# Another order of steps in two dense stages, and Pool's weight and bias jobs placed between the samples of an attention's sums

## The edit

The step list of the two dense blocks with an output projection ahead of a query projection gets another order. In the block of the sums, Pool loads the bias at the start, and behind the two value pieces of every sample it does four weight pieces and that sample's bias addition; what is left of the weight pieces follows after the last sample.

```diff
         elif has_o:
             ahead = {"oT": 3, oT[2]: 2, "oproj": 2, "stats": 1, "norm": 1, "zT": 1}
-            body = [items[0], oT[2], ("stats", 0), items[1], ("norm", 0), oproj[0], oproj[1], items[2], zT[0],
-                    oproj[2], zT[1], oproj[3], zT[2], *oT[0:2]]
+            body = [oT[2], ("stats", 0), items[0], ("norm", 0), items[1], items[2], oproj[0], zT[0], zT[1], oproj[1],
+                    zT[2], oproj[2], oproj[3], *oT[0:2]]
...
             early = EarlyBias(nc, s, own, k, bias)
+            PER_BATCH = -(-len(loader.jobs) // BATCH)
...
+                    def beside(b):
+                        for i in range(PER_BATCH * b, PER_BATCH * (b + 1)):
+                            loader.turn(pool, i)
+                        early.add(pool, b * TT, TT)
+
                     chained(pool.memset(ones[:, :], 1.0))
                     pool.memset(ones_b, 1.0).then_inc(s["e_ones"], 1)
+                    early.load(pool)
...
                             wait(pool, "e_v_whole", b + 1)
-                    early.load(pool)
-                    for i in range(len(loader.jobs) + 1):
+                            if b % 2:
+                                beside(b // 2)
+                    for i in range(PER_BATCH * BATCH, len(loader.jobs) + 1):
                         loader.turn(pool, i)
-                    for b in range(BATCH):
-                        early.add(pool, b * TT, TT)
```

## What the kernel has to compute

```python
def attention(x, ctx, Wq, Wk, Wv, Wo, bo, heads):       # layer 1
    q = fq_sym(x @ Wq); k = fq_sym(ctx @ Wk); v = fq_sym(ctx @ Wv)
    ...
    w = jax.nn.softmax(jnp.einsum('bhnd,bhmd->bhnm', q, k) * dh ** (-0.5), axis=-1)
    w = fq_zero(w)                                      # step from the largest weight of all
    return jnp.einsum('bhnm,bhmd->bhnd', w, v)... @ Wo + bo

n1 = layer_norm(x, ln1_g, ln1_b)
x = x + attention(n1, n1, Wq1, Wk1, Wv1, Wo1, bo1, heads)
x = x + attention(layer_norm(x, ln2_g, ln2_b), ctx, Wq2, Wk2, Wv2, Wo2, bo2, heads)
x = x + geglu_ff(layer_norm(x, ln3_g, ln3_b), Wff1, bff1, Wff2, bff2)
```

## The kernel as it stood

| | |
|---|---|
| median of 3 runs | 3503.2 us (3498.48 to 3504.57) |
| profiled execution: time / span | 3501.81 us / 3500.1 us |
| busy: TensorE / VectorE / ScalarE / Pool | 2954.8 / 2168.7 / 1887.1 / 792.6 us |
| mean granted TensorE clock | 0.827 |
| dense block behind the first self-attention | about 727 to 900 us of the span |
| block of the sums | about 1765 to 2300 us |
| dense block behind the second self-attention | about 2626 to 2785 us |

### Profiler output for the unedited kernel

One profiled execution on the slowest core, in us unless ns is written; L12 is line 12 of the kernel. 1 busy time (PEld: TensorE's weight loads), 2 busy tenths in 40 slices (PEclk: granted clock), 3 DMA queues, 4 the chain that ended last, 5 costly groups with the idle time before them and its releaser, 6 DMA issues. The chain is left out here.

```text
span 3500.1 us, 47844 instructions
## 1 busy us (share of the span) xinstructions
PE 2954.8 (84%) x15582; PEld 1792.7 (51%) x15594; DVE 2168.7 (62%) x3896; ACT 1887.1 (54%) x3197; POOL 792.6 (23%) x1128
## 2 busy tenths in 40 slices
PE   5979999967697999998959999349987577699999
PEld 3754444456454888886821111011116442588888
DVE  4668888746353443445659999348876586344443
ACT  3427888833253232323559999459983356232322
POOL 0022122113651000000035545820001173200000
PEclk8979999988698999998965555555558899899999
DMA  6653333234662000002586465317532221200000
GB/s 188 209 172 99 104 106 105 83 96 115 147 179 55 10 10 18 9 0 71 151 184 154 105 144 94 62 37 100 83 60 68 74 70 64 57 25 26 16 24 15
DMA packets 369947, 296.61 MB, mean 85 GB/s; under 512 B 186343, under 2 KB 294431, under 8 KB 369759
## 3 DMA queue, kind: packets, MB, share of 16 engines
q1 hardware_dynamic: 361518, 277.73, 32.8%
q0 software_dynamic: 6128, 14.59, 1.7%
q10 hardware_dynamic: 2112, 1.97, 0.3%
HBM read 177.54 MB, written 114.52 MB: 83 GB/s over the span
## 5 line engine op out<-in xcount | busy, mean ns | idle before, releaser
L1297 DVE TENSOR_REDUCE neg_max<-nat 128x1 f32<-128x512 f32 x640 | 400.7, 681 | 66.3 <-PE nat L1160 66.0
L1497 PE MATMUL nat<-k_stack,q_stack 48*128 48x512 bf16 x640 | 380.7, 604 | 70.8 <-DMA k_stack<-k1w 30.2
L1531 DVE TENSOR_REDUCE m_all<-nat 128x1 f32<-128x512 f32 x640 | 423.3, 690 | 17.9 <-PE nat L1497 17.6
L1551 ACT ACTIVATE nat<-nat,m_all 128x512 f32<-128x512 f32 x640 | 427.7, 2128 | 2.9 <-DVE m_all L1531 2.8
L749 POOL TENSOR_TENSOR rstd<-var_eps,neghalf 128x4 f32<-128x4 f32 x48 | 49.0, 1020 | 1592.0 <-DVE var_eps L955 1591.9
L1551 ACT ACTIVATION_READ_ACCUMULATOR nat<-nat,m_all 128x1 f32 x640 | 403.7, 1673 | 0.0
L975 DVE SCALAR_TENSOR_TENSOR ff<-outp,bias,gel 128x512 f32<-128x512 f32 x160 | 120.1, 750 | 419.3 <-PE outp L377 419.3
L1233 ACT ACTIVATE probs<-sT 128x1024 f32<-128x1024 f32 x320 | 328.0, 1027 | 92.4 <-PE sT L1169 84.1
L895 ACT ACTIVATE gel<-outp,bias 128x512 f32<-128x512 f32 x160 | 110.0, 688 | 351.0 <-PE outp L377 351.0
L1730 ACT ACTIVATE exps<-sT 128x1024 f32<-128x1024 f32 x320 | 293.4, 1573 | 7.1 <-PE sT L1679 7.1
L899 ACT CAST ff_hi<-ff 128x512 fp32r<-128x512 f32 x160 | 99.1, 620 | 312.0 <-DVE ff L975 312.0
(11 more groups left out here) (495 smaller groups left out, 7180.2 us busy)
## 6 DMA issues: line engine op xcount, KB each, us to landing
v<-vpad SPq DMA_DIRECT2D x64, 320.0 KB, 2.8
q_stack<-q_part SPq DMA_DIRECT2D x90, 160.0 KB, 6.0
k_stack<-k1w SPq DMA_DIRECT2D x90, 160.0 KB, 11.1
q_stack<-q_hi SPq DMA_DIRECT2D x160, 64.0 KB, 2.6
k_stack<-k_hi SPq DMA_DIRECT2D x160, 64.0 KB, 2.2
v_stack<-v SPq DMA_DIRECT2D x40, 256.0 KB, 3.1
q_stack<-q_hi SPq DMA_DIRECT2D x80, 128.0 KB, 2.7
raw<-v SPq DMA_DIRECT2D x16, 640.0 KB, 15.1
```

Source lines behind the costliest of these rows:

```text
L1297: dve.tensor_reduce(neg_max[:, n % 2, qt, 2 * pr + ab:2 * pr + ab + 1], nat[(16 * (n + 2) + t) % 3][:, :], AX.X, ALU.max, negate=True).the ...
L1497: pe.matmul(bank[i % NAT][:, :], q_stack[half, slot, g, pr, qt * P:(qt + 1) * P], k_stack[half, slot, g, pr, :], start=True, stop=True).th ...
L1531: dve.tensor_reduce(k.m_all[:, column(i // TILES, i % TILES)], bank[i % NAT][:, :], AX.X, ALU.max, negate=True).then_inc(s["e_max_ready"], 1)
L1551: act.activation(b[:, :], b[:, :], ACT.Exp, bias=k.m_all[:, col], accum_out=k.s_all[:, col]).then_inc(s["a_nat_free"], 1)
```

## Expected

ScalarE was taken to bound the self-attention sums, Pool's late jobs their end, and a chain through VectorE the dense rounds. The sum was 3503 - 69 - 24 = 3410 us, range 3388 to 3434.

## On the chip

Run time went down by 2.9%.

The changed kernel takes 3400.5 us (median of 4 runs, 3398.5 to 3403.1) against 3502.3 us for the kernel before on the same chip: ratio 0.9711, 95% interval 0.9694 to 0.9728. It is faster by 101.8 us. The profiled execution took 3403.1 us.

A forecast was written before the change was run, and what follows sets the result against it.

The forecast's parts named there:

- The jobs fit into Pool's waits: Self-attention sums: four weight jobs and one addition, 22 us, fit Pool's 28 us wait per sample; stacks loaded ahead cover lateness.
- 68.8 us of the span belong to Pool alone, give or take 3: End of the self-attention sums: Pool's weight jobs and bias additions outlast ScalarE; all 68.8 us come back, give or take 3.
- Statistics first shorten the chain, 1.5 us a round, 24 us in all: Two dense stages: 2.3 us leave VectorE's chain, additions take some back; 1.5 us a round, 8 rounds, 2 stages, 24 us.
- The output products cover the wait for the turned tile, and the query run overlaps the statistics: Dense rounds: query products run during the statistics, output products fill the turned tile's wait; no separate size given.
- Less in the first dense block: First of the two dense stages: gains less of the 24 us, because its turns hold up the queries; reduction not sized.
- Slower, if the weight loads queue behind the stacks: Sums: late conversions starve ScalarE; 8 us more per job, 11 us a sample, 90 us in all, about 3510 us; slower 0.02.

## Review

### Why the prediction was right, and which terms missed

The main cause of the outcome is Pool's tail. Before, ScalarE ended its sums at 2226.5 us, Pool went on with weight pieces and bias additions until 2295.3, and the next block began at 2302.2. With those jobs between the samples the next block begins 1.4 us behind ScalarE: 74.2 us less in the trace. A kernel with this part alone took 3425.0 us against 3499.8 us. With only the weight pieces put back behind the samples, 51.5 us of the wait were there again and the kernel took 3448.8 us.

- *The jobs fit into Pool's waits.* Right in the outcome, but it was the cover more than the fit. The prediction put 22 us a sample for four pieces and an addition into 28 us of waiting. The jobs took 24.9 to 27.7 us, and Pool's waits were 17.4 and 11.4 us at the first two steps and 23.8 to 28.0 us later. The prediction also said that a stack loaded one sample ahead covers some lateness, and it did: the exponentials ran 427.6 us from first to last (428.0 before).
- *68.8 us of the span belong to Pool alone, give or take 3.* This term was mis-sized; it measured 74.2 us in the trace. The prediction took the time from ScalarE's end to Pool's end and left out the 6.8 us from there to the next block, as if they stayed. They did not: behind Pool 6.8 us passed in two kernels with different last instructions, but in the changed kernel the next block began 1.4 us behind ScalarE's last sum. The difference, 5.4 us, is what the term lacked. What those 6.8 us consist of was not tried.
- *Statistics first shorten the chain, 1.5 us a round, 24 us in all.* Right in mechanism and size in the second dense block: at the same granted clock of 1.00 a middle round took 16.9 us in the old order and 15.3 in the new one, and from the last split to the statistics passed 4.3 and 2.6 us. (The 4.1 us of the prediction, 4.0 by its rows, come from a late, shorter round.) In the middle rounds of the first dense block the step failed: 4.0 us from the split to the statistics before and 4.1 after, since the wait for the query tile gave way to one for the attention's turned output, and at a granted clock of 1.00 a round took 17.95 us in the old order and 17.86 in the new one. That block gained all the same, 7.6 of its 12.3 us with a granted clock that rose from 0.93 to 1.00 over its five middle rounds, which the prediction had not counted on. So it is partly luck that the whole new order was worth 24.5 us over Pool's part alone. The Trainium skill, "TensorE: Matmul & The Clock Gate", table at the head, says that the queues of ScalarE, VectorE and GpSimd are strictly first in, first out; the trace agrees, since in the second block of the kernel before VectorE idled 1.61 us for a query tile while the additions that feed the statistics behind it had ended over 2 us earlier.
- *The output products cover the wait for the turned tile, and the query run overlaps the statistics.* This step failed as a source of gain of its own. With only this part of the order the kernel took 3424.9 us, no less than the 3425.0 us with the old order; with only the statistics moved it took 3405.2 us, nearly all of the change. In the second block the wait sat on VectorE's list, not on TensorE's. In the traces the dense blocks gained 31.2 us, more than the order's 24.5, since the profiled execution before also ran a part of the second block at a lower granted clock (0.87 over three rounds, against 1.00 for the same step list in another run).
- *Less in the first dense block.* Right: 12.3 us there, 18.9 us in the second. The sum of the prediction took off nothing for it.
- *Slower, if the weight loads queue behind the stacks.* The waits came, 10.1 us for the first piece and 5.8 to 8.0 us for one piece in each of the six samples after it, but one a sample there, not one a piece, and a stack loaded a sample ahead covered them. The price of this case does not come out of its own numbers: four jobs of 8 us more, on top of 22 us in a wait of 28, are 26 us too much a sample, not 11, and 90 us on 3410 are 3500, not 3510. The row maxima that VectorE takes meanwhile stayed at 691 ns (690 before). The Trainium skill, "SBUF — State Buffer", section "SBUF: two separate sides", lets VectorE and GpSimd exclude each other only over a shared pair of SBUF ports; these maxima read PSUM, and the trace agrees that they lost nothing.

The sum was 93 us and the measured gain 101.8, or 98.8 between the two profiled executions. There Pool's term gave 5.4 us more than was counted, the dense blocks 7.2 us more, and small losses of 1 to 2 us elsewhere took 6.6 back. The forecast of 3410 us came near the 3400.5 measured although two of its steps were partly wrong, because what they missed was small beside Pool's tail.

### What to carry to other kernels

At a block's end look for the engine that ends last, not for the busiest: one that is only 23% busy over the span can own 75 us of it if its side jobs stand behind its main work, and they belong into its waits. In a software pipeline, put first in the round what has everything it needs from the round before and starts the longest chain; VectorE made it wait for whatever stood ahead of it in the list (1.61 us for a query tile). Look then at what the moved work waits for in its new place: in the first dense block it was another tile, and the chain was as long as before. Rearranging only the query products and the output products gave nothing (3424.9 against 3425.0 us). And compare rounds at the same granted clock, or a gain of the clock passes for a gain of the order.

### What the runs showed of the hardware

- A block that Pool ended was followed by the next one after 6.8 us, in two kernels. Where Pool had ended earlier, the next block began 1.4 us behind ScalarE's last sum and 0.5 us behind SyncE's last issue; which of the two it hung on was not tried.
- The same step list of the second dense block ran three rounds in 54.19 us at a granted TensorE clock of 0.87 (kernel before) and in 50.82 us at 1.00 (kernel with Pool's jobs moved alone), with VectorE's busy time equal (37.78 us). Within one execution of the kernel before, rounds of the first dense block took 19.8 us at 0.91 and 17.95 us at 1.00.
- In the sums Pool's busy time over 420 us rose from 226 to 289 us beside full ScalarE and VectorE, and neither got slower.
